# A router's bias added in PSUM by TensorE, its index compared without a cast, and one filler product moved

### Which function is being tuned?

```python
def _L0_ffn_ref(x, switch_w, switch_b, w1, b1, w2, b2, w3, b3):
    ...
    x0 = x[:, :ROUTE_LEN].reshape(b, -1)
    logits = x0 @ switch_w.T + switch_b
    probs = jax.nn.softmax(logits, axis=-1)
    gate, top_idx = jax.lax.top_k(probs, TOPK)
    ...
    h = jnp.einsum('bhsd,bkfd->bkhsf', xh, w1s) + b1s[:, :, None, None, :]
    h = jax.nn.gelu(h, approximate=False)
    o = jnp.einsum('bkhsf,bkdf->bkhsd', h, w2s) + b2s[:, :, None, None, :]
    o = (o * gate[:, :, None, None, None]).sum(axis=1)
    ...
    return (x + o) @ w3.T + b3
```

### Which lines change?

The bias `switch_b` lies in `small` in every partition (`SWB_COL`). TensorE now puts identity times bias in PSUM, and the product with ones adds to it; the result is signalled as before. VectorE's add of the bias and the semaphore between it and the maximum go, and the maximum and the index search read PSUM. The one-hot comparison reads the uint32 indices instead of a float copy. On TensorE the product with ones now stands ahead of `second_num(0, 1)`, `second_num(1, 1)` behind the `place` product, and `second_num(1, 2)` behind the 32 products of `h`.

```diff
@@ tensor
+            pe.wait_ge(s["in_small"], 16)
+            mm(bk(1)[:, 0:E], ident, col(SWB_COL, E), start=True, stop=False)
             pe.wait_ge(s["probs"], 6)
             pe.wait_ge(s["eukv"], 2)
             second_num(0, 0)
             pe.wait_ge(s["num_scans2"], 1)
+            pe.wait_ge(s["lgr"], 1)
+            mm(bk(1)[:, 0:E], const("ones"), lgr[:], start=False, stop=True).then_inc(s["logit_full"], 1)
             second_num(0, 1)
-            pe.wait_ge(s["lgr"], 1)
-            mm(bk(1)[:, 0:E], const("ones"), lgr[:], start=True, stop=True).then_inc(s["logit_full"], 1)
             second_num(0, 2).then_inc(s["num_sum2"], 1)
             second_num(1, 0)
-            second_num(1, 1)
...
             mm(bk(1)[:, 64:64 + TOPK * EB], const("place"), hot[:].rearrange("p k c -> p (k c)"), start=True,
                stop=True).then_inc(s["chosen_full"], 1)
-            second_num(1, 2).then_inc(s["num_sum2"], 1)
+            second_num(1, 1)
...
                 last.then_inc(s["h_full"], 1)
+            second_num(1, 2).then_inc(s["num_sum2"], 1)
             third_residual(0)
...
             pe.wait_ge(s["in_rwkv"], 16)
-            pe.wait_ge(s["logit"], 1)
@@ vector
             dve.wait_ge(s["logit_full"], 1)
-            ins = V.tensor_tensor(logit[:], bk(1)[:, 0:E], col(SWB_COL, E), ALU.add)
-            ins.then_inc(s["logit"], 1)
-            dve.wait_ge(s["logit"], 1)
-            link(V.max(top[:], logit[:]))
+            link(V.max(top[:], bk(1)[:, 0:E]))
             V.tensor_scalar(below[:], top[:], top[:, 0:1], None, ALU.subtract).then_inc(s["below"], 1)
-            link(V.max_index(topi[:], top[:], logit[:]))
-            link(V.tensor_copy(topf[:], topi[:]))
+            link(V.max_index(topi[:], top[:], bk(1)[:, 0:E]))
             dve.wait_ge(s["in_expert"], 16)
-            V.scalar_tensor_tensor(hot[:], inner(topf[:, 0:TOPK], EB), const("iota"), outer(expert[:], TOPK),
+            V.scalar_tensor_tensor(hot[:], inner(topi[:, 0:TOPK], EB), const("iota"), outer(expert[:], TOPK),
                                    ALU.is_equal, ALU.mult).then_inc(s["hot"], 1)
```

More of the change, by code:

```diff
@@ L160, in build @@
         lgr = sb("lgr", [P, E])
-        logit = sb("logit", [P, E])
         top = sb("top", [P, 8])
         topi = sb("topi", [P, 8], U32)
-        topf = sb("topf", [P, 8])
         below = sb("below", [P, 8])
```

### What did one profiled run look like?

How to read it: one execution, slowest core, us unless ns; L and a number is a source line. 1 busy time by engine, 2 the same in 40 slices (tenths; PEclk the granted TensorE clock), 3 DMA queues, 4 the chain that set the end, 5 groups by cost and what they waited for, 6 DMA issues and landing times.

```text
span 75.8 us, 1856 instructions; the slowest of 8 cores (75.3 to 75.8 us)
## 1 busy us (share of the span) xinstructions
PE 64.5 (85%) x715; PEld 45.1 (60%) x715; DVE 63.5 (84%) x156; ACT 47.2 (62%) x101; POOL 24.1 (32%) x36
## 2 busy tenths in 40 slices
PE   4996878998899997998999998999799999878030
PEld 1325534885478685566778574445796888767010
DVE  0089999899999999996796997997898989866880
ACT  3267379039998627898499957754662079569200
POOL 7330000700599960009910000560000951390000
PEclk9999999999999999999999999999999999999965
DMA  0948999999896100000296968881000000000002
GB/s 3 205 23 274 366 276 353 335 303 349 260 325 197 25 4 9 0 0 9 36 129 98 164 116 176 162 205 29 0 0 0 0 9 0 0 0 0 4 0 69
DMA packets 4586, 8.55 MB, mean 113 GB/s; under 512 B 834, under 2 KB 3682, under 8 KB 4322
## 3 DMA queue, kind: packets, MB, share of 16 engines
q1 hardware_dynamic: 4000, 8.23, 41.8%
q10 hardware_dynamic: 578, 0.21, 1.5%
HBM read 8.29 MB, written 0.16 MB: 112 GB/s over the span
## 4 chain that ended last, share of the span: by engine, by line
PE 46%; DVE 27%; ACT 13%; issue 5%; DMA 4%; DVEq 1%
PE bank L593 7%; PE bank L584 5%; DMA lead<-in_lead 4%; PE bank L853 4%; ACT L404 3%; PE bank L631 3%; DVE fwd_even L989 3%; PE bank L882 3%; PE bank L864 3%; PE bank L706 3%; PE bank L662 2%; DVE fwd_odd L989 2%; PE bank L847 2%; DVE bwd_even L987 2%; ACT q_heads L453 2%
## 5 line engine op out<-in xcount | busy, mean ns | idle before, releaser
L404 ACT ACT_TABLE_LOAD x6 | 7.7, 1283 | 1.3 <-PEq L1396 1.2
L460 ACT ACTIVATE probs<-bank 128x1024 f32<-128x1024 f32 x6 | 5.8, 1023 | 2.5 <-PE bank L593 2.3
L601 PE MATMUL bank<-still 128*128 128x512 bf16 x15 | 5.1, 505 | 1.1 <-POOL still L328 1.1
L584 PE MATMUL bank<-consts_bf 128*128 128x256 bf16 (+1 forms) x24 | 5.2, 311 | 0.9 <-ACT k_heads L453 0.5
L987 DVE TENSOR_TENSOR_SCAN bwd_odd<-seq,numbers 128x255 f32<-128x255 f32 (+1 forms) x8 | 5.9, 755 | 0.0
L989 DVE TENSOR_TENSOR_SCAN fwd_even<-numbers,seq 128x256 f32<-128x256 f32 x8 | 5.8, 737 | 0.0
L1259 DVE TENSOR_TENSOR probs<-bank,wmask 128x1024 f32<-128x1024 f32 x4 | 4.8, 1221 | 0.6 <-PE bank L882 0.6
L987 DVE TENSOR_TENSOR_SCAN bwd_even<-seq,numbers 128x255 f32<-128x255 f32 x8 | 5.2, 668 | 0.0
L989 DVE TENSOR_TENSOR_SCAN fwd_odd<-numbers,seq 128x256 f32<-128x256 f32 (+1 forms) x8 | 5.1, 673 | 0.0
L1070 DVE TENSOR_REDUCE row_max<-bank 128x4 f32<-128x1024 f32 x4 | 4.8, 1220 | 0.0
L371 POOL TENSOR_TENSOR eu<-fwd_even,rec 128x512 f32<-128x512 f32 x1 | 1.3, 1272 | 10.1 <-DVE b2s L1193 10.1
(11 more groups left out here) (246 smaller groups left out, 181.2 us busy)
## 6 DMA issues: line engine op xcount, KB each, us to landing
switch<-in_switch SPq DMA_DIRECT2D x1, 2048.0 KB, 14.0
wmask<-decay_rows SPq DMA_DIRECT2D x1, 2048.0 KB, 16.7
weights<-in_weights SPq DMA_DIRECT2D x1, 1280.0 KB, 17.5
weights<-in_weights SPq DMA_DIRECT2D x1, 768.0 KB, 5.6
weights<-in_weights SPq DMA_DIRECT2D x1, 512.0 KB, 8.1
consts<-in_consts SPq DMA_DIRECT2D x1, 469.5 KB, 6.7
fk<-in_fside SPq DMA_DIRECT2D x1, 256.0 KB, 3.1
x<-in_x SPq DMA_DIRECT2D x1, 256.0 KB, 3.8
```

The costliest lines, as they stand in the source:

```text
L404: A.add_instruction(mybir.InstLoadActFuncSet(name=nc.get_next_instruction_name(), act_func_set_id=which))
L460: A.activation(probs[:, 2 * u + rp], pair(base + 2 * rp)[:].rearrange("p (b n) -> p b n", b=2), ACT.Exp, scale=D0 ** -0.5).then_inc(s["pro ...
L584: mm(four(base + g, n)[:, :, masked_at[kind]], identb, (later if masked_at is LATER else later_turned).unsqueeze(1).to_broadcast([P, 512 / ...
L601: mm(bk(at), still[:, 0:P], still[:], start=True, stop=True)
```

### What were the times without the change?

| | before |
|---|---|
| time, median of 3 | 77.55 us (77.45 to 77.55) |
| time of the profiled execution | 77.55 us |
| its span on the slowest core | 75.8 us |
| PE (TensorE matmul) busy | 64.5 us, 85% |
| PEld (TensorE weight load) busy | 45.1 us, 60% |
| DVE (VectorE) busy | 63.5 us, 84% |
| ACT (ScalarE) busy | 47.2 us, 62% |
| POOL (GpSimd) busy | 24.1 us, 32% |
| chain that ended last | PE 46%, DVE 27%, ACT 13%, issue 5%, DMA 4% |

### Faster or slower?

The edit cost 1.6% of the run time.

The changed kernel took 78.76 us, median of 4 runs (78.61 to 78.88), beside 77.55 us (77.45 to 77.62) for the kernel before: a ratio of 1.0156, 95% interval 1.0135 to 1.0177. It is 1.2 us slower. The prediction was 77.55 us, between 77.35 and 77.75. Two executions further down, of 85.13 and 85.49 us, in which the cores of one die showed a granted clock of 0.82 to 0.94, are left out of the comparisons.

What follows compares the result with a forecast made beforehand. The prediction took VectorE's chain from the reduced logits to the scan's end (49.82) and zF as the bound; 0.22 us gained less 0.22 spent on the moved filler is about zero, so 77.55 us, between 77.35 and 77.75.

Steps and rivals of the forecast that it cites:

- VectorE's chain up to the one-hot factor: On VectorE, from the reduced logits: without bias add (0.15 us) and cast (0.17), the one-hot factor comes 0.3 to 0.4 us sooner.
- 0.22 us of it reaches the place product: TensorE stood still only 0.22 us ahead of the place product, so only 0.22 reaches the weights and the h products.
- the gain is spent: The last filler, moved behind the h products, lands near 48.40; VectorE's second numerator product begins near 48.41 again, losing 0.22 us.
- the expert products: On TensorE behind the filler: 1.15 us, starting near 48.7, ending near 49.85, about when VectorE's scan ends.
- the sum over the changed stretch: Gain at the place product less loss at the moved filler: 0.22 less 0.22 us, about zero, giving 77.55 us.
- the two small bias matmuls: On TensorE, the two matmuls that add the bias run while it waits for the reduced logits.
- My path to a slower end: The filler lands 0.2 us later than placed, numerator product, scan and zF go with it: 77.75 us; slower by over 0.2%: 0.22.

### Why was the prediction wrong?

The main cause of the slower time: TensorE's stream grew by five instructions, and with that one more 16 KB packet of instructions was fetched on the instruction queue just as the output store was under way. On six of eight cores the store then landed 2.6 to 2.9 us after its issue and not 1.6, and those cores' spans rose to 76.2 to 76.8 us from at most 75.8 before; the time is that of the slowest core, 78.76 us against 77.55. Up to the store's issue the changed kernel was 0.1 us earlier than the one before.

It was shown from both sides. The bias product added alone to the kernel before, its result unused, gave 79.05 us, with the packet at the store on all eight cores, beside 77.72 for the kernel before. The whole changed kernel with four other products taken out, away from the changed stretch (its output lacks their term), had no sixth packet and took 77.66 us; and with 78 instructions added at its start, so that the packet came at 66 us, it took 77.63. The kernel before, measured beside these two, took 77.98 (77.90 without one execution of 85.13). Just when the packet is fetched is not explained: with 26 instructions added in place of 78, one core showed it at 68.4 us, two behind their end and five not at all.

Point by point ("filler" are the products that sum the next numerator and fill TensorE's waits; zF is the sum on VectorE that ends the stretch):

- That without the bias add and the cast VectorE's chain up to the one-hot factor gets 0.3 to 0.4 us shorter: right. The factor started 0.39 us earlier, counted from VectorE's first instruction (45.68 - 4.03 before, 45.48 - 4.22 after).
- That 0.22 us of it reaches the place product, which spreads the chosen experts' weights, and the 32 products of h behind it: the direction was right, the size too small. They started 0.32 and 0.39 us earlier.
- That the gain is spent where VectorE waits for the filler that was moved behind the products of h: right, and visible as a 0.21 us wait on that filler in the profile after. What remained was 0.1 us at the products behind zF, on all eight cores, where I had zero.
- That the expert products (1.15 us on TensorE) end in time, so that zF does not wait for them: wrong by a little. They got the filler ahead of them, and zF waited 0.17 us for them. They are now what sets the end of the stretch, in place of the scan.
- That the sum over the changed stretch, about zero, is the change of the time: this is the step that failed. The stretch measured -0.1 us; a term of +1.2 us behind the output store's issue was missing. I had counted the two small bias matmuls as free because they run while TensorE waits. As work they are free. As instructions they lengthened the stream, and the packet that this called for met the store.
- My path to a slower end, a filler that lands 0.2 us later than I placed it, did not happen. It landed earlier, and the time went beyond the range for a reason that was in none of the rows I read.

The page before could have made me ask. It shows five instruction packets over 1430 matmuls and weight loads, and in its last slices the output store with no work beside it. In the trace before, on core 0, the fifth packet began when 1260 of TensorE's 1464 recorded instructions had started; at 205 to 306 instructions a packet, as in the changed kernel, a sixth was due near the end. Whether five more instructions would call for it, these counts don't tell.

### What carries over to other kernels?

When a change adds or removes instructions, look at the instruction queue's packets before and after, and above all whether one now falls on the last store: here four instructions added to the kernel before cost 1.3 us, and 78 more, added early in the changed kernel, gave its 1.2 us back. Compare the spans core by core; two short cores among six long ones of the same program pointed to an event that happens or doesn't, and not to a longer stretch. And look in the trace at what an edit that is meant to be neutral does by itself: with three warming products less, two cores lost about 0.9 us elsewhere.

### What did the runs show of the hardware that I had not expected?

- A single 16 KB instruction packet ahead of the output store delayed its landing from 1.6 us to between 2.6 and 3.2 us. On the core read closely (core 7 after the change) the last sixteenth of the output, 8.1 KB, moved at 7 to 17 GB/s and only from the packet's end on; the landing came 0.95 to 1.15 us after that end on all fourteen cores that showed it.
- Whether the packet falls on the store differs between cores that run the same program in the same execution: with five instructions more, six did and two fetched it behind their end, near 77 us.
- With 10 in place of 13 warming products at the start, two of eight cores ran their first fp32 pairs in 1.0 to 1.2 us and not in about 0.67, until 10 us, and ended about 0.9 us later than the other six; the profile's granted clock read 1.00 from 5 to 10 us on both kinds of core. Why these two is not shown.
